# Neighbour rows of the lower levels' stride-1 convolutions: two crossed 64x64 products on one map in place of one 128x128 product on a shifted second map

## The chip, the cores and the metric

One Trainium2 chip, all 8 of its cores; each core runs the same program on its own inputs. The metric is the device time of the slowest core in microseconds. The kernel before takes 599.02 us (median of 3 runs, 598.41 to 599.6).

## The reference

`x` has 2 images of 64 channels, 128 x 128 pixels, float32. The output is `x` after two additions: `x + L0(gn(x))`, then `x + L1(gn(x))`, where `gn` normalizes groups of channels.

`L0` is a small encoder and decoder. A basic block is two 3x3 convolutions with an addition:

```
def basic_block(x, w1, w2, stride=1, ds=None):
    out = relu(conv3(x, w1, stride) * BN_S)
    out = conv3(out, w2, 1) * BN_S
    identity = conv1x1(x, ds, stride) * BN_S if ds is not None else x
    return relu(out + identity)
```

Level 0 (128 x 128) has two blocks, e0b0 and e0b1. Level 1 (64 x 64, "half") has e1b0, whose first convolution has stride 2 and which has a 1x1 shortcut, and e1b1. Level 2 (32 x 32, "quarter") has e2b0 and e2b1 in the same way. Two 2x2 transposed convolutions, dec0 and dec1, lead back up with additions of the earlier maps. `L1` is a deformable 3x3 convolution, whose offsets come from another 3x3 convolution. All convolutions have 64 channels in and out (the offsets' has 18 out). The change touches the six 3x3 convolutions with stride 1 of levels 1 and 2: e1b0c2, e1b1c1, e1b1c2, e2b0c2, e2b1c1 and e2b1c2.

## The kernel before

Four cores share an image. Each core computes the whole of `L0` of its image and then its own 32 rows of `L1`.

**Layout.** A map of 64 channels lies in SBUF as pairs of rows: partitions 0 to 63 (`LO`) hold the channels of the even row of a pair, partitions 64 to 127 (`HI`) those of the odd row. A column of zeros stands on each side, a pair of zeros above and below (`HX`, `HT` for the half level, `QX`, `QT` for the quarter level). One product with 128 x 128 weights then yields both output rows of a pair. Of the three rows that each output row needs, two lie in its own pair: these are the **main** products, one for each kernel column `kx`. The third is the odd row of the pair above, for the even output row, and the even row of the pair below, for the odd one. These are the **beside** products. In the kernel before they read a second map (`HXB`, `HTB`, `QXB`, `QTB`; `hx_beside` and so on in the trace), in which the needed rows are written with a shift: `LO` holds the even output row's neighbour, `HI` the odd one's. Its 128 x 128 weights then have two 64 x 64 blocks on the diagonal and zeros elsewhere.

**Stages.** First the level-0 layers (lines 700 to 870), then the lower levels in order of layers (lines 877 to 889), the decoder (line 800), the offsets' convolution and the sampling. A layer of the half level has 4 tiles of 8 pairs (512 columns, one PSUM bank), one of the quarter level 2 tiles of 8 pairs (256 columns).

**PE.** `halving` (line 754) makes the stride-2 convolutions, 9 products per tile (line 764). `plain` (line 769) makes the stride-1 ones: it waits until the previous layer's tile t has been taken out of PSUM (`emptied`, line 772), does 3 main products (line 777), in e1b0c2 and e2b0c2 2 products for the shortcut (line 784), waits for the previous layer's tile t + 1 (line 787), since the beside products reach one pair into it, and does 3 beside products (line 789). The products are float32, and each stands in the trace as two MATMUL records with a LDWEIGHTS record each. PE works through them in program order.

**ACT.** `relu_tiles` (line 1149) takes a tile out of PSUM in three operations: the main map (line 1155) and the two halves of the beside map (lines 1156 and 1157); only the third raises the semaphore that PE waits on. It does so for all layers but e1b1c2 and e2b1c2, which DVE takes in `add_relu_tiles` (line 1490, 1493), into the main map alone.

**POOL.** After the last level-0 product it clears the eight maps of the lower levels (line 1804), and ACT waits for that before its first tile (line 1242). Then it clears the offsets' map (line 1806), for which SP waits (line 612) before it loads the ramps (line 615).

**The host** lays the weights out: `by_pairs` (line 1919) for the level-0 layers and for the six, in `w3` with the slots `MAIN` and `BESIDE`.

Of the kernel before, what the change touches and what calls it, by code (L numbers as in the profile page):

```python
# [22 lines left out]
P = 128  # L23
BN_S = float(1.0 / np.sqrt(1.0 + 0.001))
IMAGES, CH, H0, W0 = 2, 64, 128, 128
# [5 lines left out]
K = 3  # L31
TAPS = K * K
PAIRS = H0 // 2
X_HALO = 2
# [5 lines left out]
V1, V2, V3, V4 = range(TERMS)  # L40
INNER, OUTER = (V2, V3), (V4, V1)
MAIN, BESIDE = range(2)
CHUNK = 8
CHUNKS_OF = PAIRS // CHUNK
STEPS_OF = CHUNKS_OF * len(PAIRED)
# [4 lines left out]
BESIDE_RING = 3  # L50
RING_PAIRS = TERM_RING * CHUNK
V_BANKS = BANKS // 2


PLAIN = ["e1b0c2", "e1b1c1", "e1b1c2", "e2b0c2", "e2b1c1", "e2b1c2"]
# [11 lines left out]
HALF, QUART = Level(H0 // 2, 4), Level(H0 // 4, 2)  # L67
# [110 lines left out]
def build(nc, x, w4, w3, w3h, wds, wdec, woff, boff, wdef, wtaps, gmat, ident, mask_table, sel, rampc, selg, places, rownums,  # L178
          out):
    es = ExitStack()  # L180
    with es:
# [38 lines left out]
        X = m("xm", [P, PAIRS + 2 * X_HALO, W0 + 2])  # L220
# [35 lines left out]
        def small_map(name, level):  # L256
            return in_v(name, [P, level.pairs + 2, level.side + 2])

        HX, HXB = (small_map(n, HALF) for n in ("hx", "hx_beside"))
        HT, HTB = (small_map(n, HALF) for n in ("ht", "ht_beside"))  # L260
        QX, QXB, QT, QTB = (small_map(n, QUART) for n in ("qx", "qx_beside", "qt", "qt_beside"))
        assert in_v.at <= V_END

        raw = Map(S_AT)("raw", [P, PAIRS, W0])
# [62 lines left out]
        def sem(name):  # L327
            return E(nc.semaphore(name))
# [32 lines left out]
        act_tiles = sem("act_tiles")  # L361
# [76 lines left out]
        RELU, IDENT = ACT.Relu, ACT.Identity  # L438
        LO, HI = slice(0, CH), slice(CH, P)
# [4 lines left out]
        def tile_of(at, level):  # L444

            return by_rows(bank(at)[:, 0:level.step * level.side], level.side)
# [35 lines left out]
        def inner_rows(t, level, tile):  # L482

            return t[:, 1 + level.step * tile:1 + level.step * (tile + 1), 1:1 + level.side]
# [210 lines left out]
        def _(pe):  # L695
# [6 lines left out]
            def main_products(n, v, to, start):  # L702

                i, first = n // CHUNKS_OF, n % TERM_RING * CHUNK
                if n % CHUNKS_OF == 0:
                    pe.wait_ge(u_made, i + 1)
                pe.wait_ge(main_made[v], n + 1)
                settled(pe)
                pe.matmul(by_rows(to, PAIR_W), u4[:, i, v, MAIN, :], terms[:, v, first:first + CHUNK, :], start=start, stop=False,  # L709
                          skip_group_check=True)  # L710
# [55 lines left out]
                                           skip_group_check=True)  # L766
                    mm.then_inc(pe_tiles, 1)

            def plain(layer, src, src_beside, level, prev, shortcut=None, halo=0):
                for t in range(level.tiles):  # L770
                    at = PE_AT[layer] + t
                    emptied(prev, t + 1)
                    bank_free(at)
                    r0, o = 1 + level.step * t, tile_of(at, level)
                    layer_weights = w3s[:, PLAIN.index(layer)]
                    for kx in range(K):
                        pe.matmul(o, layer_weights[:, kx, MAIN, :], src[:, r0:r0 + level.step, kx:kx + level.side],  # L777
                                  start=kx == 0, stop=False, skip_group_check=True)
                    if shortcut is not None:

                        for kind in range(2):
                            first = halo + 2 * level.step * t + kind
                            rows = shortcut[:, first:first + 2 * level.step - 1:2, 1:2 * level.side:2]
                            pe.matmul(o, wdss[:, 0 if level is HALF else 1, kind, :], rows, start=False, stop=False,  # L784
                                      skip_group_check=True)

                    emptied(prev, min(t + 2, level.tiles))
                    for kx in range(K):
                        mm = pe.matmul(o, layer_weights[:, kx, BESIDE, :], src_beside[:, r0:r0 + level.step, kx:kx + level.side],  # L789
                                       start=False, stop=kx == K - 1, skip_group_check=True)  # L790
                    mm.then_inc(pe_tiles, 1)

# [82 lines left out]
                settled(pe)  # L875

            halving("e1b0c1", X, HALF, X_HALO, x_ready)
            plain("e1b0c2", HT, HTB, HALF, "e1b0c1", X, X_HALO)
            plain("e1b1c1", HX, HXB, HALF, "e1b0c2")
            plain("e1b1c2", HT, HTB, HALF, "e1b1c1")  # L880
            halving("e2b0c1", HX, QUART, 1, lambda t: emptied("e1b1c2", HALF.tiles // QUART.tiles * (t + 1)))
            plain("e2b0c2", QT, QTB, QUART, "e2b0c1", HX, 1)
            plain("e2b1c1", QX, QXB, QUART, "e2b0c2")
            plain("e2b1c2", QT, QTB, QUART, "e2b1c1")
            emptied("e2b1c2", QUART.tiles)
            deconv("dec0", QX, QUART, 1)
            pe.wait_ge(dve_tiles, DVE_AT["dec0"] + 4)
# [220 lines left out]
        def _(act):  # L1108
            def norm(c):
                act.activation(x_rows(X, CHUNK * c, CHUNK)[:, :, 1:1 + W0], x_raw[:, CHUNK * c:CHUNK * (c + 1)], IDENT,  # L1110
                               bias=gn[:, 10:11], scale=gn[:, 9:10]).then_inc(normed, 1)

            def terms_below(n):

                p, at = n % CHUNKS_OF, n % TERM_RING * CHUNK
                for v in range(TERMS):
# [29 lines left out]
                    rows = x_rows(X, CHUNK * p, CHUNK)[:, :, 1:1 + W0]  # L1146
                    act.activation(rows, rows, RELU).then_inc(x_relu, 1)  # L1147

            def relu_tiles(layer, dst, dst_beside, level):

                for t in range(level.tiles):
                    at = PE_AT[layer] + t
                    act.wait_ge(pe_tiles, at + 1)
                    src, cols, first = tile_of(at, level), slice(1, 1 + level.side), level.step * t
                    act.activation(inner_rows(dst, level, t), src, RELU, scale=BN_S)
                    act.activation(dst_beside[LO, first + 2:first + 2 + level.step, cols], src[HI], RELU, scale=BN_S)
                    act.activation(dst_beside[HI, first:first + level.step, cols], src[LO], RELU, scale=BN_S).then_inc(act_tiles, 1)

            def relu_tmp(layer, tiles):
                for t in tiles:  # L1160
# [79 lines left out]
                if n > 0:  # L1240
                    relu(n - 1)
            act.wait_ge(half_borders, 1)
            relu_tiles("e1b0c1", HT, HTB, HALF)
            relu_tiles("e1b0c2", HX, HXB, HALF)
            relu_tiles("e1b1c1", HT, HTB, HALF)
            relu_tiles("e2b0c1", QT, QTB, QUART)
            relu_tiles("e2b0c2", QX, QXB, QUART)
            relu_tiles("e2b1c1", QT, QTB, QUART)
            relu_tmp("dec0", range(4))
            act.wait_ge(shift_made, 1)  # L1250
            for n in range(HALF.tiles):
# [534 lines left out]
        @block.gpsimd  # L1786
        def _(pool):

            pool.memset(zeros[:], 0.0)
            for t in (X, S):  # L1790
                pool.memset(t[:, 0:X_HALO, :], 0.0)
                pool.memset(t[:, X_HALO + PAIRS:, :], 0.0)
                ins = pool.memset(x_rows(t, 0, PAIRS)[:, :, 0:W0 + 2:W0 + 1], 0.0)
            ins.then_inc(borders, 1)


            for part in range(2):
                conv_terms(pool, 0, part)


            pool.wait_ge(even_made, STEPS_OF)
            settled(pool)
            for t in (HX, HXB, HT, HTB, QX, QXB, QT, QTB):
                ins = pool.memset(t[:], 0.0)
            ins.then_inc(half_borders, 1)
            pool.memset(offs[:], 0.0).then_inc(offs_cleared, 1)

            pool.wait_ge(final_rows, HALF.tiles)
            settled(pool)
            pool.memset(odd_pairs[:, :, 0:OWN_PAD], 0.0)  # L1810
            pool.memset(odd_pairs[:, :, OWN_PAD + W0:], 0.0).then_inc(own_borders, 1)

            split_offsets(pool, 1)

            def save_x():

                for par, half in enumerate((LO, HI)):
                    pool.dma_start(x1d[:, par:H0 - 1 + par:2, :], x_rows(X, 0, PAIRS)[half, :, 1:1 + W0]).then_inc(x1_out, 16)
                    pool.dma_start(x1o[:, par:OWN - 1 + par:2, :], own_raw[half, X_HALO:X_HALO + OWN // 2, :]).then_inc(x1_out, 16)
                pool.wait_ge(x1_out, 64)  # L1820

            pool.wait_ge(own_picked, PICKS)
            pool.wait_ge(flag_set, 1)
            wanted = pool.value_load(flag[0:1, 0:1], min_val=0, max_val=1)
            with pool.If(wanted > 0):
                save_x()
            pool.nop().then_inc(x_saved, 1)

            pool.wait_ge(x1_in, 16 * 4)
            settled(pool)  # L1830
            pool.memset(val[:, VAL_RING - 1], 0.0).then_inc(val_cleared, 1)
# [84 lines left out]
    return t  # L1916


def by_pairs(taps):

    w = np.zeros((2, CH, K, 2, 2, CH), np.float32)
    for row_in in range(2):
        for row_out in range(2):
            w[row_in, :, :, MAIN, row_out] = taps[:, row_in - row_out + 1]
    w[0, :, :, BESIDE, 0] = taps[:, 0]
    w[1, :, :, BESIDE, 1] = taps[:, 2]
    return w.reshape(P, K, 2, P)


# [69 lines left out]
```

## Time and profile before

| | us |
|---|---|
| median of 3 runs (lowest, highest) | 599.02 (598.41, 599.6) |
| span of the profiled execution (slowest core) | 596.6 |
| median of the runs less that span | 2.4 |
| PE busy | 540.3 (91%) |
| PE weight loads, which overlap its products | 301.0 (50%) |
| DVE busy | 336.2 (56%) |
| ACT busy | 261.5 (44%) |
| POOL busy | 25.9 (4%) |

The time of the profiled execution is given as its span alone, from the first to the last instruction of the slowest core; the timed runs also contain what lies around it, and the table has the difference. In the views of the trace, PE is the matrix product and PEld its weight load. Busy time is added up over instructions. A product's duration holds the time to stream its columns and the way through the array, and the next one starts before it has ended, so the distance from start to start is what a product costs in a row of products. "128*128 128x512" is the size of the weights and the partitions x elements of the result. "Idle before" is the time that the engine stood still before these instructions, with what ended it.

### The profile page before, as it was taken

To read this page: it belongs to the slowest core of one execution; us is meant where nothing else is said; L and a number is where in the kernel's file an instruction comes from. 1 tells how busy PE (TensorE), PEld (TensorE's weight loads), DVE (VectorE), ACT (ScalarE), POOL (GpSimd) and SP (SyncE) were. 2 spreads that over 40 slices of the span, in tenths; PEclk is the share of its full clock that TensorE was granted. 3 is DMA by queue.
4 is the path that set the end of the run, shared out by engine and by line. 5 is a ranking of instruction groups with operands and counts; after the bars stand their busy time and mean duration, and the time that the engine had idled before them with its cause. 6 is when DMAs were issued, how large, how long until landed. Compare 5 with 4: busy or idle time off the path is not lost.

```text
span 596.6 us, 5668 instructions; the slowest of 8 cores (593.1 to 596.6 us)
## 1 busy us (share of the span) xinstructions
PE 540.3 (91%) x1766; PEld 301.0 (50%) x1766; DVE 336.2 (56%) x580; ACT 261.5 (44%) x341; POOL 25.9 (4%) x33
## 2 busy tenths in 40 slices
PE   0799999999999999999999999985896779989996
PEld 0564344434344443444444446842643568877884
DVE  3787787788876778630003911059737775666310
ACT  0265554444556444522222311338329775685110
POOL 4000000000000000043000000000002100000000
PEclk9999999999999999999999999999796787999888
DMA  8500640000000000460000000000310000000001
GB/s 233 162 2 0 203 127 2 0 1 0 1 1 1 0 2 0 143 218 5 1 0 1 0 1 0 0 1 1 73 30 16 15 2 1 0 16 1 18 21 22
DMA packets 12886, 19.67 MB, mean 33 GB/s; under 512 B 9274, under 2 KB 10394, under 8 KB 11576
## 3 DMA queue, kind: packets, MB, share of 16 engines
q1 hardware_dynamic: 12568, 17.71, 10.3%
q10 hardware_dynamic: 288, 1.57, 1.0%
q8 instruction: 18, 0.29, 0.2%
q14 instruction: 12, 0.10, 0.1%
HBM read 16.71 MB, written 1.49 MB: 31 GB/s over the span
## 4 chain that ended last, share of the span: by engine, by line
PE 82%; DVE 6%; ACT 5%; issue 3%; DMA 2%; SPq 0%; POOLq 0%; DVEq 0%; ACTq 0%
PE psum L717 19%; PE psum L709 18%; PE psum L764 7%; PE psum L789 7%; PE psum L777 6%; PE psum L1007 6%; PE psum L961 5%; PE psum L817 3%; DMA x_raw<-x 2%; ACT dist L1276 2%; PE psum L846 2%; PE psum L800 2%; PE psum L919 2%; PE psum L983 2%; PE psum L784 2%
## 5 line engine op out<-in xcount | busy, mean ns | idle before, releaser
L717 PE MATMUL psum<-terms_beside,u 128*128 128x512 f32 x256 | 126.5, 596 | 4.8 <-issue 4.6
L709 PE MATMUL psum<-terms,u 128*128 128x512 f32 x256 | 125.7, 593 | 0.9 <-DVE terms L1448 0.5
L717 PEld LDWEIGHTS psum<-terms_beside,u 128*128 128x128 f32 x256 | 47.4, 190 | 70.4 <-issue 70.3
L709 PEld LDWEIGHTS psum<-terms,u 128*128 128x128 f32 x256 | 48.3, 190 | 62.0 <-issue 60.6
L1122 ACT ACTIVATE terms_beside<-terms 64x2048 f32<-64x2048 f32 x24 | 45.8, 1908 | 60.4 <-DVE terms L1448 60.4
L961 PE MATMUL psum<-hat,win 128*128 128x144 f32 x256 | 48.4, 328 | 5.3 <-DVE hat L1656 2.7
L961 PEld LDWEIGHTS psum<-hat,win 128*128 128x128 f32 x256 | 42.5, 207 | 12.4 <-issue 10.8
L1276 ACT ACTIVATE dist<-psum 128x1024 f32<-128x1024 f32 x36 | 36.8, 1030 | 21.4 <-PE psum L919 21.2
L846 PE MATMUL psum<-zeros 128*128 128x256 f32 x100 | 28.6, 443 | 16.3 <-DMA x_raw<-x 16.3
L1503 DVE SCALAR_TENSOR_TENSOR xm<-xm,raw 128x2048 f32<-128x2048 f32 x4 | 8.9, 2287 | 60.5 <-PE psum L789 60.5
L1646 DVE TENSOR_SCALAR dist<-dist 128x1024 f32<-128x1024 f32 x36 | 26.5, 735 | 25.9 <-ACT dist L1276 25.6
L1448 DVE TENSOR_TENSOR terms<-xm 128x512 f32<-128x512 f32 x64 | 39.9, 686 | 1.5 <-ACT xm L1110 1.5
L1448 DVE TENSOR_TENSOR terms<-sm 128x512 f32<-128x512 f32 x64 | 39.9, 687 | 0.0
L1459 DVE COPY terms_beside<-terms 64x2048 f32<-64x2048 f32 x24 | 29.3, 1223 | 18.5 <-PE psum L717 17.3
L1007 PE MATMUL psum<-val,wdefs 128*128 128x256 f32 (+3 forms) x120 | 37.9, 448 | 0.0
L1470 DVE TENSOR_TENSOR psum<-mid,psum 128x512 f32<-128x512 f32 x32 | 22.3, 696 | 24.3 <-ACT mid L1133 23.9
L1147 ACT ACTIVATE xm<-xm 128x1024 f32<-128x1024 f32 x16 | 17.0, 1061 | 41.9 <-DVE xm L1483 41.9
L846 PEld LDWEIGHTS psum<-zeros 128*128 128x128 f32 x100 | 22.6, 230 | 21.5 <-issue 17.8
L764 PE MATMUL psum<-xm,w3hs 128*128 128x512 f32 x72 | 33.3, 621 | 0.0
L919 PE MATMUL psum<-offs,sels 128*128 128x384 bf16 (+2 forms) x120 | 25.9, 341 | 6.1 <-ACT dist L1283 3.0
L1259 ACT ACTIVATE val<-psum 128x432 f32<-128x432 f32 (+3 forms) x30 | 13.7, 472 | 26.9 <-PE psum L961 15.9
L1656 DVE TENSOR_TENSOR hat<-dist 128x512 f32<-128x512 f32 x36 | 25.0, 695 | 0.4
(178 smaller groups left out, 663.0 us busy)
## 6 DMA issues: line engine op xcount, KB each, us to landing
raw<-x SPq DMA_DIRECT2D x4, 1024.0 KB, 11.6
x_raw<-x SPq DMA_DIRECT2D x3, 1024.0 KB, 11.6
w3s<-w SPq DMA_DIRECT2D x1, 2304.0 KB, 15.0
later_w4s<-w ACTq DMA_DIRECT2D x1, 1152.0 KB, 6.9
w3hs<-w3h SPq DMA_DIRECT2D x1, 1152.0 KB, 7.7
x_raw<-x SPq DMA_DIRECT2D x2, 512.0 KB, 15.9
out<-outt SPq DMA_DIRECT2D x6, 128.0 KB, 2.8
woffs<-woff SPq DMA_DIRECT2D x1, 576.0 KB, 16.9
```

The costliest lines, as they stand in the source:

```text
L709: pe.matmul(by_rows(to, PAIR_W), u4[:, i, v, MAIN, :], terms[:, v, first:first + CHUNK, :], start=start, stop=False, skip_group_check=True)
L717: return pe.matmul(to, u4[:, n // CHUNKS_OF, v, BESIDE, :], terms_beside[:, n % BESIDE_RING, v, :], start=False, stop=True, skip_group_che ...
L764: mm = pe.matmul(tile_of(at, level), w3hs[:, HALVING.index(layer), kx, kind, :], rows, start=kx == 0 and kind == 0, stop=kx == K - 1 and k ...
L777: pe.matmul(o, layer_weights[:, kx, MAIN, :], src[:, r0:r0 + level.step, kx:kx + level.side], start=kx == 0, stop=False, skip_group_check= ...
L789: mm = pe.matmul(o, layer_weights[:, kx, BESIDE, :], src_beside[:, r0:r0 + level.step, kx:kx + level.side], start=False, stop=kx == K - 1, ...
L846: pe.matmul(psum[:, IDLE_BANK, 0:TERMS * PAIR_W], zeros[:, 0:P], zeros[:], start=True, stop=True)
L919: mm = pe.matmul(to[:, row:row + rows], sels[:, 2 * n + axis, :], offs[:, r0:r0 + rows, strip:strip + 2, :], start=True, stop=True, skip_g ...
L961: mm = pe.matmul(dst[:, :, :, q:q + PS], win[s % 2][:, strip, i + 1, :], hats_, start=True, stop=True, skip_group_check=True)
L1007: mm = pe.matmul(to[:, :, q:q + rows], wdefs[:, k, :], samples, start=k == 0 and q == 0, stop=k == TAPS - 1, skip_group_check=True)
L1122: ins = act.activation(beside_terms(HI, n, 0, CHUNK), ring_terms(LO, at + 1, CHUNK), ACT.Copy)
L1276: act.activation(dist_at(s, n), psum[:, slot:slot + 2, :], ACT.Abs).then_inc(dist_abs, 1)
L1448: dve.tensor_tensor(terms[:, v, first:first + CHUNK, :], a, c, op).then_inc(main_made[v], 1)
```

## The change

The four beside maps go. `relu_tiles` writes the main map alone, in one operation per tile, which raises the semaphore. POOL clears four maps and not eight. In `plain` each beside product becomes two products of 64 x 64 on the main map: one reads partitions 0 to 63 of the pair below (`r0 + 1`) and adds to output partitions 64 to 127; the other reads partitions 64 to 127 of the pair above (`r0 - 1`) and adds to output partitions 0 to 63. The host crosses the two blocks of the weights, so that each lies on the partitions of its input. The waits, the order of the tiles, the main products and the shortcut stay, as do the level-0 layers.

```diff
+ABOVE_BELOW = 1
...
-        HX, HXB = (small_map(n, HALF) for n in ("hx", "hx_beside"))
-        HT, HTB = (small_map(n, HALF) for n in ("ht", "ht_beside"))
-        QX, QXB, QT, QTB = (small_map(n, QUART) for n in ("qx", "qx_beside", "qt", "qt_beside"))
+        HX, HT = (small_map(n, HALF) for n in ("hx", "ht"))
+        QX, QT = (small_map(n, QUART) for n in ("qx", "qt"))
...
                     emptied(prev, min(t + 2, level.tiles))
                     for kx in range(K):
-                        mm = pe.matmul(o, layer_weights[:, kx, BESIDE, :], src_beside[:, r0:r0 + level.step, kx:kx + level.side],
+                        pe.matmul(o[HI], layer_weights[LO, kx, ABOVE_BELOW, CH:P],
+                                  src[LO, r0 + 1:r0 + 1 + level.step, kx:kx + level.side],
+                                  start=False, stop=kx == K - 1, skip_group_check=True)
+                        mm = pe.matmul(o[LO], layer_weights[HI, kx, ABOVE_BELOW, 0:CH],
+                                       src[HI, r0 - 1:r0 - 1 + level.step, kx:kx + level.side],
                                        start=False, stop=kx == K - 1, skip_group_check=True)
                     mm.then_inc(pe_tiles, 1)
...
-            def relu_tiles(layer, dst, dst_beside, level):
+            def relu_tiles(layer, dst, level):
 
                 for t in range(level.tiles):
                     at = PE_AT[layer] + t
                     act.wait_ge(pe_tiles, at + 1)
-                    src, cols, first = tile_of(at, level), slice(1, 1 + level.side), level.step * t
-                    act.activation(inner_rows(dst, level, t), src, RELU, scale=BN_S)
-                    act.activation(dst_beside[LO, first + 2:first + 2 + level.step, cols], src[HI], RELU, scale=BN_S)
-                    act.activation(dst_beside[HI, first:first + level.step, cols], src[LO], RELU, scale=BN_S).then_inc(act_tiles, 1)
+                    src = tile_of(at, level)
+                    act.activation(inner_rows(dst, level, t), src, RELU, scale=BN_S).then_inc(act_tiles, 1)
...
-            for t in (HX, HXB, HT, HTB, QX, QXB, QT, QTB):
+            for t in (HX, HT, QX, QT):
                 ins = pool.memset(t[:], 0.0)
...
-def by_pairs(taps):
+def by_pairs(taps, crossed=False):
...
-    w[0, :, :, BESIDE, 0] = taps[:, 0]
-    w[1, :, :, BESIDE, 1] = taps[:, 2]
+    above, below = (1, 0) if crossed else (0, 1)
+    w[above, :, :, BESIDE, 0] = taps[:, 0]
+    w[below, :, :, BESIDE, 1] = taps[:, 2]
...
-        "w3": np.stack([by_pairs(by_in(n)) for n in PLAIN], 1),
+        "w3": np.stack([by_pairs(by_in(n), crossed=True) for n in PLAIN], 1),
```

The other lines of the diff leave the beside maps out of the calls of `plain` and `relu_tiles`.

## Rows read from the trace of the kernel before

**Rows 1.** Span and mean granted clock of the fastest and the slowest core.
```profile
core 4: 593.1 us, clock 0.964
core 6: 596.6 us, clock 0.957
```

**Rows 2.** The page: busy us and share of each engine.
```profile
PE 540.3 (91%) x1766; PEld 301.0 (50%) x1766; DVE 336.2 (56%) x580; ACT 261.5 (44%) x341; POOL 25.9 (4%) x33
```

**Rows 3.** Table by stage: start:end, length, busy of PE, PEld, DVE, ACT, POOL; clock; DMA.
```profile
294.60:363.80 69.20, 69.20 (x162) 30.18 (x161) 22.60 (x28) 16.07 (x27) 0.00 (x0) 1.00 0.00 1
363.80:391.40 27.60, 26.45 (x117) 21.48 (x115) 2.57 (x6) 6.87 (x18) 0.00 (x0) 1.00 0.00 0
```

**Rows 4.** Chain of waits in the lower levels: start, us, what.
```profile
294.79 2.58 PE psum L777 x6
...
299.19 2.58 PE psum L789 x6
...
379.41 1.30 PE psum L777 x6
380.71 0.05 issue
380.76 1.53 PE psum L789 x6
...
386.18 0.05 issue
386.23 1.53 PE psum L789 x6
...
390.37 0.02 issue
```

**Rows 5.** Lines L789, L1156, L1157: x count: min/median/max ns, first and last start, forms.
```profile
L789 PEld LDWEIGHTS psum<-ht_beside,w3s x48: 187/189/189, 298.6 to 362.9; 128*128 128x128 f32 x48
L789 PE MATMUL psum<-ht_beside,w3s x48: 590/592/593, 299.0 to 363.4; 128*128 128x512 f32 x48
L789 PE MATMUL psum<-hx_beside,w3s x24: 590/592/593, 325.1 to 342.7; 128*128 128x512 f32 x24
L789 PE MATMUL psum<-qt_beside,w3s x24: 377/378/454, 374.4 to 390.0; 128*128 128x256 f32 x24
L789 PE MATMUL psum<-qx_beside,w3s x12: 377/378/454, 380.8 to 384.5; 128*128 128x256 f32 x12
L1156 ACT ACTIVATE ht_beside<-psum x8: 594/596/597, 272.4 to 344.0; 64x512 f32<-64x512 f32 x8
L1157 ACT ACTIVATE qt_beside<-psum x4: 377/377/377, 369.0 to 385.7; 64x256 f32<-64x256 f32 x4
```

**Rows 6.** Timeline around 380: start us, us, engine, line, operation [idle before].
```profile
379.45 0.39 ACT L1155 ACTIVATE qx<-psum 128x256 f32<-128x256 f32 x1 [2.36 <-PE psum L789]
380.24 0.38 ACT L1157 ACTIVATE qx_beside<-psum 64x256 f32<-64x256 f32 x1
380.73 1.16 PEld L789 LDWEIGHTS psum<-qx_beside,w3s 128*128 128x128 f32 x6 [0.42 <-issue]
```

**Rows 7.** Timeline of POOL's clearing and the first tile taken by ACT.
```profile
263.75 1.97 POOL L1804 MEMSET hx_beside<- 128x2244 f32 x1
271.13 0.61 POOL L1804 MEMSET qt_beside<- 128x612 f32 x1
271.77 0.60 ACT L1155 ACTIVATE ht<-psum 128x512 f32<-128x512 f32 x1 [8.20 <-POOL qt_beside L1804]
```

**Rows 8.** Timeline of weight loads beside running products, from 322 on.
```profile
322.57 2.74 PE L777 MATMUL psum<-hx,w3s 128*128 128x512 f32 x6
323.00 0.19 PEld L777 LDWEIGHTS psum<-hx,w3s 128*128 128x128 f32 x1 [0.24 <-issue]
```

**Rows 9.** Small products elsewhere: L1057's load, and L1019 in the chain of waits.
```profile
L1057 PEld LDWEIGHTS psum<-far x2: 79/80/82, 464.0 to 464.0; 128*1 128x1 f32 x2
589.48 1.97 PE psum L1019 x18
```

More of the change, by code:

```diff
@@ L767, in halving, with plain @@
                     mm.then_inc(pe_tiles, 1)
-            def plain(layer, src, src_beside, level, prev, shortcut=None, halo=0):
+            def plain(layer, src, level, prev, shortcut=None, halo=0):
                 for t in range(level.tiles):
@@ L877, in _ @@
             halving("e1b0c1", X, HALF, X_HALO, x_ready)
-            plain("e1b0c2", HT, HTB, HALF, "e1b0c1", X, X_HALO)
-            plain("e1b1c1", HX, HXB, HALF, "e1b0c2")
-            plain("e1b1c2", HT, HTB, HALF, "e1b1c1")
+            plain("e1b0c2", HT, HALF, "e1b0c1", X, X_HALO)
+            plain("e1b1c1", HX, HALF, "e1b0c2")
+            plain("e1b1c2", HT, HALF, "e1b1c1")
             halving("e2b0c1", HX, QUART, 1, lambda t: emptied("e1b1c2", HALF.tiles // QUART.tiles * (t + 1)))
-            plain("e2b0c2", QT, QTB, QUART, "e2b0c1", HX, 1)
-            plain("e2b1c1", QX, QXB, QUART, "e2b0c2")
-            plain("e2b1c2", QT, QTB, QUART, "e2b1c1")
+            plain("e2b0c2", QT, QUART, "e2b0c1", HX, 1)
+            plain("e2b1c1", QX, QUART, "e2b0c2")
+            plain("e2b1c2", QT, QUART, "e2b1c1")
             emptied("e2b1c2", QUART.tiles)
@@ L1242, in _ @@
             act.wait_ge(half_borders, 1)
[L1243 to L1248, printed above, removed]
+            relu_tiles("e1b0c1", HT, HALF)
+            relu_tiles("e1b0c2", HX, HALF)
+            relu_tiles("e1b1c1", HT, HALF)
+            relu_tiles("e2b0c1", QT, QUART)
+            relu_tiles("e2b0c2", QX, QUART)
+            relu_tiles("e2b1c1", QT, QUART)
             relu_tmp("dec0", range(4))
```

## The prediction

> **What bounds the kernel now.** I first read the spans of all cores [rows 1]: the eight lie between 593.1 and 596.6 us, so one core speaks for all. The profiled core's span is 596.6 us; the three timed runs have a median of 599.02, that is 2.4 us around the span. I make the sum on durations of this execution and add it to 599.02. Runs of this kernel differ by 1.2 us, so about 0.2% is what a measurement can tell from no change; I use that bound throughout.
>
> Then the busy shares of the page [rows 2]: PE is busy 91% of the span and no other engine over 56%. The changed layers are six stride-1 convolutions of the lower levels. The table by stage [rows 3] shows them: in the 69.2 us from 294.6 on, PE is busy all 69.2, ACT 16.07 and DVE 22.60; in the next 27.6 us PE is busy 26.45. The granted clock is 1.00 in both, the 2.4 GHz level. The chain of waits [rows 4] consists, from 294.79 to 390.37, of nothing but PE rows and two gaps of 0.05 us. So here time is PE passes: six passes (three products of float32, two passes each) take 2.58 us with 512 columns and 1.30 us with 256. One pass T is 0.430 or 0.217 us. Whatever ACT, DVE or POOL do less is hidden unless a PE wait ends on it.
>
> **The work that goes.** Per tile two of ACT's three operations go, some 0.596 us each in a tile of the half level and 0.377 in one of the quarter level [rows 5]: 12 x 2 x 0.596 + 6 x 2 x 0.377 = 18.8 us of ACT. What hides them is PE: the main products (2.58 us) and, in the first layer of each level, the shortcut lie between a tile's end and the beside products that need its neighbour. In the half level ACT's three operations (three times 0.60 = 1.8 us) are done before 2.58 us have passed. In the quarter level without shortcut they are not: ACT's third operation starts at 380.24 and takes 0.38, and the beside products' first weight load starts at 380.73, 0.42 idle [rows 6]. With one operation ACT would be done at 379.84, before the main products are. The cost of each of these two waits is in the chain: the gap of 0.05 and then 1.53 instead of 1.30 us for six passes, 0.28 us [rows 4]. So **-0.56 us**, the whole gain that the copies can give.
>
> POOL clears four maps less (1.97 + 1.97 + 0.61 + 0.61 = 5.2 us of clearing) before ACT may write its first tile [rows 7]. ACT started at 271.77, when POOL was done, but PE was in the halving layer until 294.6 and needs that tile only then: 0. SP's load of the ramps, queued behind POOL's last clearing, is issued some 5 us earlier and is needed after 430 us: 0. POOL's and SP's next waits are far behind. DVE's part is untouched. The weights that are loaded have the same size. PE's waits stay the same in number and place. Without this cover (were ACT's three operations exposed in all 18 tiles) 18.8 us would be at stake; they are not.
>
> **The work that comes.** 54 beside products, 36 with 512 and 18 with 256 columns, 108 passes in all [rows 5], become 108 products of 64 x 64, 216 passes, each with a weight load of 64 rows and 64 columns. No row shows such a product, so I bound it. From above: each takes the time of a full one and runs alone, then every product costs 2T more: 36 x 0.860 + 18 x 0.433 = 38.8 us. From below: call A the product that reads partitions 0 to 63 and adds into the upper half of the output partitions, B the other; B's two passes run wholly beside A's, and cost nothing more; a gain too can't be excluded, if a pass of a quarter of the array streams faster (a rival below). I take the case between that the order of issue gives: A and B use different rows and different output partitions, but their passes come as A1 A2 B1 B2 A1 and so on. A2 can't start beside A1, which holds its rows; B1 can run beside A2, B2 beside the next A1. That is 2T per pair, as before, and one pass T more per tile, at whose ends A1 and B2 run alone: 12 x 0.430 + 6 x 0.217 = **+6.5 us**. Why this rather than the upper end: in every row of this trace PE starts passes as fast as the array can stream them, with weights loaded meanwhile (a load starts about every 0.43 us and takes 0.19 while the passes stand back to back [rows 8]), so nothing but the array's occupation holds the next pass. It is a choice, and the weakest step. The Trainium skill (TensorE: Matmul & The Clock Gate, Measured speedup vs the span model) gives products on different tiles a start only about 4 ns apart; by that the sum would have the 6.5 too, while a strictly serial array gives 38.8. No row of this trace can say which holds for float32 passes.
>
> The small loads themselves don't bind: L1019's products of 64 columns follow each other every 1.97/18 = 0.11 us with a full load each [rows 9], so two loads fit in a pass of 0.217.
>
> **The switches.** Each tile goes from full-array products to quarter ones and back: 36 times, less the last, after which PE waits for DVE anyway, 35. The price lies between 0 (the next pass streams right behind) and that of a pass that starts only after the previous has ended, which is the 0.28 us of the two gaps in [rows 4]: there no load was ahead and the array had run empty. The only other shape in the trace, 128 x 1 [rows 9], had waited for DVE and tells nothing. I take the upper end, as the only row in which passes don't overlap: a change of the array's division is likelier to let the pipeline run empty than not. Two of the 35 places are the gaps that I have already removed as waits, so it is 35 x 0.28 = **+9.8 us**. The Trainium skill (TensorEngine Tiling (Array Packing), Key Properties) states that a change of tiling mode drains TensorE; this rule speaks against the change, and this trace has no such change to compare. By it the sum has the 9.8; without it, none.
>
> Sum: -0.56 + 6.5 + 9.8 = +15.7, **614.7 us**, 2.6% slower. Nothing later gives it back: behind this stage come products on QX, which wait for its last tile. Both lists are one queue on PE, so 15.7 us go to the end undivided. The likeliest case's own range is 604.9 (switches free) to 618.
>
> **The rivals.**
> *The two products never overlap.* All 216 passes run one after another: 38.8 + 9.8 - 0.6 = +48.0, 647 us (637 with free switches). For it: passes here always run one by one, and both products add into one bank, on different partitions. Against it: nothing in the rows; rows and partitions are disjoint.
> *Overlap, but a load waits for the pass that holds its rows.* In the rows above loads run under passes on the same 128 rows [rows 8], which speaks against it; in a divided array it may differ. A load then costs between 0.080 (one column) and 0.189 us (128 columns) [rows 5, 9], I take the middle, 0.134, for 64: 108 x 0.134 = 14.5, 629 us. The Trainium skill (TensorE: Matmul & The Clock Gate, What overlaps and what doesn't) says that a load overlaps running products only when its row group differs; this trace's full-array loads disagree.
> *Nothing is lost.* Both switches and pass order are free: -0.56, 598.5 us, no change. Speaking for it, the chain has no idle place except those 0.28; against it, A1 needs B1 beside it though A2 stands between.
> *It is faster.* The other side needs one mechanism: a pass of a quarter of the array takes less than T, because fewer rows and columns are fed. With a share f of T, beside passes fall by 38.8 x (1 - f), the overhang is 6.5 x f and the switches 9.2 net. It gains from f under 0.65, that is a 512-column pass under 0.28 us; at f = 0.5 it is -19.4 + 3.2 + 9.2 = -7.0, 592 us. Against it: full-array passes cost by columns streamed (0.430 for 512, 0.217 for 256), and those stay the same.
> *The change doesn't do what it says*: the chip runs each small product as a full-array one with the rest idle. Then there is no overlap and no switch: +38.8 - 0.6, 637 us.
>
> **Chances.** The forecast 0.42, no overlap 0.30, loads exposed 0.10, full-array execution 0.02: slower by over 0.2% together 0.84. Nothing lost 0.10. Faster 0.06. The forecast is the likeliest case, 614.7, not a mean. The range must leave out no more than 2 in 10: it begins at 604, below the forecast with free switches, and ends at 648, above the serial case with all switches; outside lie "nothing lost" and "faster", 0.16.
>
> **What would show it.** In the changed profile the quarter products' passes on PE should be 216, with starts in pairs (A2 with B1) and a tile's three pairs of products spanning about 7T: 3.0 us in the half level, 1.5 in the quarter. If they span 12T, 5.2 and 2.6 us, the serial rival holds; 3.8 us or so in the half level, exposed loads. A gap before the first quarter pass and before the first full pass behind it shows the switch: 0.28 us each if right, none if wrong. ACT should have 36 operations less and end its tile before PE asks; POOL's clearing should be done some 5 us earlier, near 267, without effect. The granted clock should stay 1.00 through the stage; if it falls while quarter passes run, my T is wrong for it. A span of the stage from 294.6 to the decoder's first pass of other than 96.8 + 15.7 us puts the error in this stage; the same stage with another total puts it behind.

## The result and the profile after

The changed kernel takes 604.47 us (median of 4 runs, 604.03 to 605.15), the kernel before 599.11 in the same comparison: a ratio of 1.0091, with a 95% interval of 1.0078 to 1.0104. It is 5.4 us slower. The forecast was 15.7 us slower. The sign and the place were right, and two of the three terms were too large.

The page of the changed kernel has these busy times (against [rows 2]):

```profile
span 602.4 us, 5844 instructions; the slowest of 8 cores (599.2 to 602.4 us)
PE 544.5 (90%) x1874; PEld 291.6 (48%) x1874; DVE 336.1 (56%) x580; ACT 242.8 (40%) x305; POOL 21.0 (3%) x29
```

ACT has 36 instructions and 18.7 us less, POOL 4.9 us less and PE 108 passes more, as the change says. Yet PE's busy time rose by only 4.2 us: 216 small passes are about as busy as 108 full ones, since a busy moment of PE counts once, however many passes run in it.

The timeline of PE in the second tile of e1b0c2, from its first small products to the beginning of the next tile (start, us, engine, line, operation; L789 is the product of the lower neighbour rows, L792 the upper one):

```profile
307.33 0.64 PE L789 MATMUL psum<-ht,w3s 64*64 64x512 f32 x1
307.33 0.64 PE L792 MATMUL psum<-ht,w3s 64*64 64x512 f32 x1
307.81 0.59 PE L789 MATMUL psum<-ht,w3s 64*64 64x512 f32 x1
307.81 0.59 PE L792 MATMUL psum<-ht,w3s 64*64 64x512 f32 x1
...
309.52 0.59 PE L789 MATMUL psum<-ht,w3s 64*64 64x512 f32 x1
309.53 0.59 PE L792 MATMUL psum<-ht,w3s 64*64 64x512 f32 x1
310.05 0.30 PEld L777 LDWEIGHTS psum<-ht,w3s 128*128 128x128 f32 x2 [0.81 <-issue]
```

Each pass of the one starts with a pass of the other, within 0.01 us, from the very first: there is no pass that runs alone at either end. The weight load of the next full product shows the other matter. In the full rows a load runs some 0.43 us ahead of its pass [rows 8]. Here it has been idle for 0.81 us and starts only at 310.05, 0.52 us behind the last small pass, and its pass with it.

The same in the chain of waits (start, us, what), for a tile without shortcut (against [rows 4]):

```profile
324.78 2.77 PE psum L777 x6
327.55 0.57 PE psum L789
328.12 0.01 PE psum L792
328.13 0.42 PE psum L789
...
330.27 1.06 PE psum L777 x2
```

Six full passes take 2.77 us where they took 2.58, the first small pass adds 0.57 where a pass takes 0.43. That is 0.19 + 0.14 = 0.33 us for a tile's way back from the quarter products and into them (0.344 in the mean of all tiles, see below). The timeline of the same tile shows what these two are made of:

```profile
327.48 0.13 PEld L789 LDWEIGHTS psum<-hx,w3s 64*64 64x64 f32 x1 [0.76 <-issue]
327.48 0.64 PE L789 MATMUL psum<-hx,w3s 64*64 64x512 f32 x1
...
327.54 0.13 PEld L789 LDWEIGHTS psum<-hx,w3s 64*64 64x64 f32 x1
...
327.96 0.59 PE L789 MATMUL psum<-hx,w3s 64*64 64x512 f32 x1
...
329.68 0.59 PE L789 MATMUL psum<-hx,w3s 64*64 64x512 f32 x1
...
330.20 0.30 PEld L777 LDWEIGHTS psum<-hx,w3s 128*128 128x128 f32 x2 [0.81 <-issue]
330.20 1.13 PE L777 MATMUL psum<-hx,w3s 128*128 128x512 f32 x2
```

First, the load waits. The six full passes end at 327.55 and a pass lasts 0.59, so the last one started at 326.96 and its columns were in 0.43 later, at 327.39; the first small load starts 0.09 us after that, at 327.48. On the way back it is the same: 329.68 + 0.43 = 330.11, and the load starts at 330.20.

Second, the pass behind that load takes longer than 0.43 us until the next one starts: 0.48 for the small one (327.48 to 327.96), and 0.54 for the full one (1.13 us for two passes, less the 0.59 of the last), that is 0.05 and some 0.10 more. So a switch costs 0.14 us on the way in and 0.19 on the way back.

The second part goes with the width of the weights, 64 or 128 columns, and is as long as the distance of the two loads that start there (327.48 to 327.54; 0.30 us for two loads of 0.19, so 0.11). I take it for the load that otherwise runs under an earlier pass; no run varies it by itself.

The Trainium skill (TensorEngine Tiling (Array Packing), Key Properties) has the rule that a change of tiling mode drains TensorE. This trace agrees as far as that no load for the new division starts before the columns of the last pass are in; whether the array is empty by then can't be read from it, since the 0.09 us are less than the 0.16 us (0.59 less 0.43) by which the trace has a pass end behind its columns.

Since the clock is 1.00 throughout, one distance measures the whole stage: from the first main product of e1b0c2 to the decoder's first product. I call it **the stage**. Before it is 391.45 - 294.62 = 96.83 us (96.82 on cores 0 and 3). The rows after, on core 3:

```profile
295.50 2.74 PE L777 MATMUL psum<-ht,w3s 128*128 128x512 f32 x6
...
397.74 3.68 PE L804 MATMUL psum<-qx,wdecs 128*128 128x512 f32 x8 [1.10 <-DVE qx L1495]
```

It is 102.24 us, hence 5.42 more; core 0 has 102.25. The runs differ by 5.36 (by the interval, 4.7 to 6.2), so within that nothing is given back or lost behind the stage. The decoder's first product waits for DVE as long as before (1.10 us, 1.09 before), so the last switch is hidden. The table by stage has the same stretch:

```profile
295.50:397.70 102.20, 101.14 (x385) 43.66 (x383) 25.17 (x34) 7.70 (x15) 0.00 (x0) 1.00 0.00 0
```

PE's busy time in it is 5.49 us more than before (101.14 against 69.20 + 26.45 [rows 3]), so the switches count as busy and leave no idle gap on PE, unlike what the prediction says under "What would show it".

### The profile page after: what moved, and what is told of

Same layout as the page of the kernel before. It is cut to its first block, busy times and chain, and to the rows that moved or that the text cites. A ratio compares the mean times of both kernels' runs of the same rounds, so it can differ in the third digit from the quotient of the medians.

```text
span 602.4 us, 5844 instructions; the slowest of 8 cores (599.2 to 602.4 us)
## 1 busy us (share of the span) xinstructions
PE 544.5 (90%) x1874; PEld 291.6 (48%) x1874; DVE 336.1 (56%) x580; ACT 242.8 (40%) x305; POOL 21.0 (3%) x29
## 4 chain that ended last, share of the span: by engine, by line
PE 83%; DVE 7%; ACT 4%; issue 3%; DMA 3%; SPq 0%; POOLq 0%; DVEq 0%; ACTq 0%
PE psum L717 19%; PE psum L709 18%; PE psum L777 7%; PE psum L764 7%; PE psum L789 7%; PE psum L965 6%; PE psum L1011 6%; PE psum L821 3%; DMA x_raw<-x 3%; PE psum L850 2%; PE psum L923 2%; PE psum L804 2%; PE psum L784 2%; ACT dist L1278 1%; PE psum L843 1%
## 5 line engine op out<-in xcount | busy, mean ns | idle before, releaser
L1159 ACT ACTIVATE ht<-psum 128x512 f32<-128x512 f32 x8 | 4.8, 599 | 49.1 <-PE psum L764 29.5
```

## The experiments

Each kernel differs from the changed kernel, but for one that differs from the kernel before. The stage varies by some hundredths between cores, the time of a run by several tenths; so the verdicts rest on the stage. The kernel before had medians of 598.12 to 599.11 us in the comparisons, and e5_same_corner, e7_full_array and e10_two_apart were timed only twice. This table is worked out from the timelines (first main product and first decoder product, core 0):

| kernel | round trips into quarter products | stage, us | ratio to before (95% interval) |
|---|---|---|---|
| before | 0 | 96.82 | |
| changed | 18 | 102.25 | 1.0091 (1.0078 to 1.0104) |
| e1_twice | 36 | 108.46 | 1.0192 (1.0174 to 1.0210) |
| e2_two_tiles | 9 | 99.15 | 1.0028 (1.0019 to 1.0038) |
| e3_apart | 18 | 116.04 | 1.0318 (1.0299 to 1.0336) |
| e4_one_only | 18 | 102.12 | 1.0077 (1.0059 to 1.0095) |
| e5_same_corner | 18 | 140.79 | 1.0729 (1.0710 to 1.0748) |
| e6_full_rows | 18 | 102.30 | 1.0083 (1.0068 to 1.0098) |
| e7_full_array | 0 | 134.90 | 1.0638 (1.0605 to 1.0671) |
| e8_share | 0 | 96.25 | 0.9987 (0.9978 to 0.9996) |
| e9_by_layer | 5 | 97.78 | 1.0008 (0.9999 to 1.0017) |
| e10_two_apart | 18 | 102.36 | 1.0091 (1.0062 to 1.0120) |

### e1_twice: more switches

```diff
                     for kx in range(K):
+                        if kx == K - 1:
+                            emptied(prev, min(t + 2, level.tiles))
+                            beside(0)
+                            beside(1)
                         pe.matmul(o, layer_weights[:, kx, MAIN, :], src[:, r0:r0 + level.step, kx:kx + level.side],
...
-                    emptied(prev, min(t + 2, level.tiles))
-                    for kx in range(K):
...
+                    mm = beside(2)
```

> Each tile goes to quarter products and back twice instead of once: main 0, main 1, three neighbours... that is, the pairs of kx 0 and 1 now stand ahead of the last main product, the third pair at the end. The number of products is the same. Theory (a switch between full and quarter products costs about 0.17 us, a round trip 0.34, whatever stands between): 18 more round trips, 604.5 + 6.1 = 610.6 us. Rival 1 (the 5.4 us are spread over the quarter products, which stream 3 to 4% slower): the number of switches doesn't matter, 604.5. Rival 2 (a switch costs the 0.28 us of the prediction each way and something else gave time back): 604.5 + 18 x 0.56 = 614.6.

Measured: 610.05 us, stage 108.46, 6.21 more than the changed kernel for 18 more round trips, 0.345 each. The products are the same in kind and number, so what costs is the switch, not the small products. Both rivals fall (604.5 and 614.6).

### e2_two_tiles: fewer switches

```diff
-                for t in range(level.tiles):
...
+                for t in range(0, level.tiles, 2):
+                    main(t)
+                    main(t + 1)
+                    beside(t)
+                    beside(t + 1)
```

> Main products of two tiles, then the neighbour products of the same two: 9 round trips instead of 18, every product kept. Theory (0.34 us a round trip): 604.5 - 3.1 = 601.4 us. Rival 1 (quarter products slower in themselves): 604.5. A second rival is that holding back the first tile's end makes ACT late for the next layer: then a new PE wait of up to 0.5 us per layer in the quarter level, 601.4 + 1.5 = 602.9.

Measured: 600.24 us, stage 99.15, 3.10 less for 9 fewer, 0.344 each. No new wait appears. With the three kernels on one line, a switch costs 0.172 us in the mean of both ways, and the last one is hidden, because PE then waits for DVE: 96.25 + 0.172 x 35 = 102.27 for the changed kernel (102.25 measured), 96.25 + 0.172 x 17 = 99.17 here (99.15), 96.25 + 0.172 x 71 = 108.46 (108.46). The 96.25 is the stage of e8_share, without the two PE waits and without switches.

### e3_apart: pairs torn apart

```diff
                     for kx in range(K):
                         pe.matmul(o[HI], layer_weights[LO, kx, ABOVE_BELOW, CH:P],
...
+                    for kx in range(K):
                         mm = pe.matmul(o[LO], layer_weights[HI, kx, ABOVE_BELOW, 0:CH],
```

> All three products of the lower neighbour rows (rows 0 to 63 of the array) first, then all three of the upper ones (rows 64 to 127), the same products otherwise. Theory A (each quarter works through its own products, and PE starts a product ahead of earlier ones of another quarter): they still overlap wholly, 604.5 us. Theory B (products start in program order, so only neighbours in the order overlap): the three of one quarter run alone for 5 or 6 passes before the others can begin, 12 x 5 x 0.43 + 6 x 5 x 0.217 = 32.3 us more, 636.8 us.

Measured: 617.42 us, stage 116.04, 13.8 more than the changed kernel. Neither theory holds. PE's timeline of one tile (L789 the lower, L793 the upper products):

```profile
330.06 1.50 PE L789 MATMUL psum<-hx,w3s 64*64 64x512 f32 x3
...
330.98 0.64 PE L793 MATMUL psum<-hx,w3s 64*64 64x512 f32 x1
331.40 0.59 PE L789 MATMUL psum<-hx,w3s 64*64 64x512 f32 x1
331.46 0.59 PE L793 MATMUL psum<-hx,w3s 64*64 64x512 f32 x1
```

In the program all six lower passes stand ahead of the upper ones. Two run alone (330.06 and 0.48 later), then the first upper pass starts at 330.98 beside the third, ahead of the lower passes of 331.40, 331.83 and 332.26. So PE does start a pass ahead of earlier ones that wait for another quarter, but of three at most here. Two passes T late per tile are 12 x 0.86 + 6 x 0.43 = 12.9 of the 13.8 us; the remaining 0.9 is the 0.05 us by which the upper passes stand behind the lower ones, 18 times. One pass earlier, at 330.54, four lower passes were waiting, and the upper one didn't start.

### e4_one_only: one product of each pair

```diff
-                        mm = pe.matmul(o[LO], layer_weights[HI, kx, ABOVE_BELOW, 0:CH],
-                                       src[HI, r0 - 1:r0 - 1 + level.step, kx:kx + level.side],
-                                       start=False, stop=kx == K - 1, skip_group_check=True)
```

> The upper neighbour products are left out (the output rows that need the row above lack that part); the lower ones stay. Theory (the second product of a pair is free): 604.5 us as with both. Rival (the second slows the first, or its loads do): faster by what it costs; if the quarter products' passes were slowed by a tenth by their partner, 6 x 0.04 x 12 + 6 x 0.02 x 6 = 3.6 us less, 600.9.

Measured: stage 102.12 against 102.25. The second product of a pair costs at most 0.13 us in all 54 pairs together. The time is 603.27 us and the interval of its ratio overlaps with that of the changed kernel. What lies in the 1 us between the medians isn't in the stage. The kernel before was 0.4 us lower in this comparison too (598.72 against 599.11); for the rest I have no cause. The timeline shows the lower passes alone at the same distance as in pairs, and loads under passes on the same rows:

```profile
326.76 2.79 PE L789 MATMUL psum<-hx,w3s 64*64 64x512 f32 x6
327.24 0.13 PEld L789 LDWEIGHTS psum<-hx,w3s 64*64 64x64 f32 x1 [0.30 <-issue]
327.67 0.13 PEld L789 LDWEIGHTS psum<-hx,w3s 64*64 64x64 f32 x1 [0.30 <-issue]
```

2.79 us less the way of the last pass (0.59) are five distances, 0.44 with the first one's 0.05 in them. A load of 64 columns takes 0.13 us, and the passes don't wait for it. That disposes of the rival of exposed loads between small passes, and of the "faster" one: a pass on a quarter of the array isn't shorter than a full one. The Trainium skill (TensorE: Matmul & The Clock Gate, What overlaps and what doesn't) lets a load overlap running products only when its row group differs from theirs. These rows disagree.

### e5_same_corner: both products on one quarter

```diff
-                        mm = pe.matmul(o[LO], layer_weights[HI, kx, ABOVE_BELOW, 0:CH],
-                                       src[HI, r0 - 1:r0 - 1 + level.step, kx:kx + level.side],
+                        mm = pe.matmul(o[HI], layer_weights[LO, kx, ABOVE_BELOW, CH:P],
+                                       src[LO, r0 + 1:r0 + 1 + level.step, kx:kx + level.side],
...
```

> The second product of each pair is a second copy of the first (same rows, same columns of the array), in place of the upper one: the lower rows' part is added twice and the upper one's is missing. Theory (only different rows and columns of the array overlap, two products on one quarter stand in line): 12 passes a tile, 604.5 + 36 x 0.860 + 18 x 0.433 = 643.3 us, and the stage from the first main product to the decoder's first, 102.24 us in the changed kernel, is 141.0. Rival (pairs of small products overlap whatever they hold): 604.5.

Measured: 642.06 us (643.3 expected), stage 140.79 (141.0 expected). On one quarter the passes stand in line, 0.86 us for two:

```profile
329.50 1.02 PE L792 MATMUL psum<-ht,w3s 64*64 64x512 f32 x2
330.36 1.02 PE L789 MATMUL psum<-ht,w3s 64*64 64x512 f32 x2
331.22 1.02 PE L792 MATMUL psum<-ht,w3s 64*64 64x512 f32 x2
```

So the 38.8 us of the serial rival were a right price (38.54 measured between the two stages), for a case that didn't occur.

### e6_full_rows: all rows, half of the columns

```diff
-                        pe.matmul(o[HI], layer_weights[LO, kx, ABOVE_BELOW, CH:P],
-                                  src[LO, r0 + 1:r0 + 1 + level.step, kx:kx + level.side],
+                        pe.matmul(o[HI], layer_weights[:, kx, ABOVE_BELOW, CH:P],
+                                  src[:, r0 + 1:r0 + 1 + level.step, kx:kx + level.side],
...
```

and in the same way for the other product.

> Both products of a pair read all 128 partitions, with the zeros of the weights on the half that isn't wanted, and write 64 output partitions each: 128 rows x 64 columns in place of 64 x 64, the same result. Theory (rows held in common put products in line): 643 us, stage 141 us. Rival 1 (different columns are enough to overlap): 604.5, stage 102.2. Both theories expect the switch to cost the same 0.34 us a round trip.

Measured: 603.63 us, stage 102.30. My theory falls and the rival holds: two products on all 128 rows, with different data, overlap when they hold different columns. Whether different rows alone would be enough, with the same columns, no run here shows.

```profile
328.21 0.59 PE L789 MATMUL psum<-hx,w3s 128*64 128x512 f32 x1
328.21 0.14 PEld L789 LDWEIGHTS psum<-hx,w3s 128*64 128x64 f32 x1 [0.29 <-issue]
328.21 0.59 PE L792 MATMUL psum<-hx,w3s 128*64 128x512 f32 x1
```

The price of the switch is the same as with 64 x 64 products: the stage is 0.05 us longer for 35 switches. Both products of a pair add into one bank at the same time, on different partitions. The Trainium skill (PSUM — Partial Sum Buffer, PSUM bank collisions raise a hardware error) allows this for different column tiles; this trace agrees.

### e7_full_array: two full products, no switch

```diff
...
+                        pe.matmul(o, layer_weights[:, kx, ABOVE_BELOW, :], src[:, r0 + 1:r0 + 1 + level.step, kx:kx + level.side],
+                                  start=False, stop=False, skip_group_check=True)
+                        mm = pe.matmul(o, layer_weights[:, kx, ABOVE_BELOW, :], src[:, r0 - 1:r0 - 1 + level.step, kx:kx + level.side],
...
```

They take the place of the two small products.

> The two neighbour products of a pair as full 128 x 128 products on the one map, one of the pair below and one of the pair above, with both blocks of the crossed weights in each (so each output row also gets a neighbour part that isn't its own; the amount of work on PE is that of two full products). No change of the array's division anywhere. Theory (the switches cost 0.344 us a round trip, full passes stand in line): stage from the first main product to the decoder's first = 96.26 + 38.8 = 135.1 us, 5.7 us less than the 140.8 of the run with two products on one quarter, which has the same number of passes in line and 18 round trips; time 637. Rival (no price on the switch; passes of quarter products are longer): 140.8 and 642.

Measured: 636.32 us, stage 134.90. It is 5.89 us below e5_same_corner, with as many passes in line; 35 switches at 0.172 are 6.0. So a second pair of kernels, with twelve passes a tile in place of six, gives nearly the same price of the switch (0.168).

### e8_share: the gain of shorter copies alone

This one starts from the kernel before:

```diff
-                    act.activation(inner_rows(dst, level, t), src, RELU, scale=BN_S)
-                    act.activation(dst_beside[LO, first + 2:first + 2 + level.step, cols], src[HI], RELU, scale=BN_S)
+                    main = act.activation(inner_rows(dst, level, t), src, RELU, scale=BN_S)
+                    if level is QUART:
+                        main.then_inc(quarter_main, 1)
+                    else:
+                        act.activation(dst_beside[LO, first + 2:first + 2 + level.step, cols], src[HI], RELU, scale=BN_S)
...
+            def quarter_rows_above(layer, dst, dst_beside):
+                for t in range(QUART.tiles):
+                    dve.wait_ge(quarter_main, QUART.tiles * SHARED.index(layer) + t + 1)
+                    first = 1 + QUART.step * t
+                    dve.tensor_copy(dst_beside[LO, first + 1:first + 1 + QUART.step, 1:1 + QUART.side],
+                                    dst[HI, first:first + QUART.step, 1:1 + QUART.side]).then_inc(quarter_above, 1)
```

In the quarter level PE waits for DVE's copy as well as for ACT's.

> The kernel before, with its second maps and full products, but in the quarter level DVE copies one of the two shifted halves from the main map while ACT does the other. No product and no switch changes, so it measures the gain of shorter copies alone. Theory (two PE waits of 0.28 us go): the stage from the first main product to the decoder's first falls from 96.82 to 96.26 us, and the time from 599.0 to 598.5. Rival (the new wait for DVE arrives no earlier than ACT's third copy did): 96.8 and 599.0.

Measured: 597.62 us against 598.45, a ratio of 0.9987 (0.9978 to 0.9996), stage 96.25, 0.57 less than before. The timeline at the place of the first of the two waits (against [rows 6]):

```profile
379.76 0.38 ACT L1165 ACTIVATE qx_beside<-psum 64x256 f32<-64x256 f32 x1
379.76 0.29 DVE L1507 COPY qx_beside<-qx 64x256 f32<-64x256 f32 x1 [3.23 <-ACT qx L1160]
380.25 1.25 PEld L794 LDWEIGHTS psum<-qx_beside,w3s 128*128 128x128 f32 x6
380.44 1.46 PE L794 MATMUL psum<-qx_beside,w3s 128*128 128x256 f32 x6
```

The loads are no longer idle before the beside products, and six passes take 1.46 us and not 1.53. It is the only kernel here that is faster than the kernel before and the changed one.

### e9_by_layer: as few switches as the order allows

```diff
+                beside_first = layer == "e1b1c1"
...
+                for products in (beside, main) if beside_first else (main, beside):
+                    for t in range(level.tiles):
+                        products(t)
```

`main` and `beside` hold the products of one tile; in e1b1c1 the `start` and `stop` flags and the semaphore change places with them.

> The changed kernel with all main products of a layer ahead of all its neighbour products, and in e1b1c1 the other way round, so that two layers share a switch: 5 round trips between full and quarter products instead of 18, all products kept. Theory (0.344 us a round trip, from 36, 18 and 9 of them): stage 96.05 + 5 x 0.344 = 97.8 us, time 599.0 + 1.0 = 600.0. Rival (holding whole layers back makes PE wait for ACT at the layers' borders): a wait of about 0.6 us at up to three borders, stage 99.5, time 601.7.

Measured: 599.32 us against 598.45, a ratio of 1.0008 (0.9999 to 1.0017), which can't be told from no change; stage 97.78, where 96.25 + 0.172 x 9 = 97.80. The rival falls: with no more than 0.02 us left over there is no room for its waits, and in the chain the twelve main passes of a whole layer stand with nothing between.

```profile
379.23 0.21 PE psum L798
...
381.17 2.79 PE psum L779 x12
383.97 0.36 PE psum L798
384.33 0.21 PE psum L798
```

Twelve full passes take 2.79 us (2.60 without a switch) and the first small one 0.36 (0.22): 0.33 us a round trip, with 256 columns as with 512.

### e10_two_apart: how far PE looks ahead

```diff
-                    for kx in range(K):
+                    for kx in range(2):
                         pe.matmul(o[HI], layer_weights[LO, kx, ABOVE_BELOW, CH:P],
...
+                    for kx in range(2):
+                        mm = pe.matmul(o[LO], layer_weights[HI, kx, ABOVE_BELOW, 0:CH],
...
```

followed by one product of each kind for kx 2.

> The order lower 0, lower 1, upper 0, upper 1, lower 2, upper 2 in place of strict pairs. With three and three apart the first upper pass started two passes late, beside the third lower pass and ahead of the last three. Theory (PE starts a pass ahead of up to three waiting ones of another quarter): here the first upper pass has only three to overtake, so it starts with the first lower one, stage 102.2 us, 604 us in all. Rival (only one product, two passes, can be overtaken): it starts two passes late again, 12 x 0.86 + 6 x 0.43 = 12.9 us more, stage 115.1.

Measured: 603.61 us, stage 102.36. The first upper pass starts 0.02 us behind the first lower one, though three lower passes stand ahead of it:

```profile
298.98 0.64 PE L789 MATMUL psum<-ht,w3s 64*64 64x512 f32 x1
299.00 0.64 PE L793 MATMUL psum<-ht,w3s 64*64 64x512 f32 x1
299.46 0.59 PE L789 MATMUL psum<-ht,w3s 64*64 64x512 f32 x1
```

Together with e3_apart: three waiting passes are overtaken, four or five are not. Whether the limit is in passes or in instructions with their loads, these two kernels don't tell.

## Why the prediction was wrong

**What bounds the kernel: right.** The stage is a row of PE passes, its growth of 5.42 us is the growth of the whole (5.36) within the interval, and nothing behind it gives any back.

**The work that goes, -0.56 us: right.** With the copies shortened in the quarter level alone, and nothing else changed on PE (e8_share), it is -0.57 us in the stage. That ACT's 18.7 us, POOL's earlier end and SP's earlier load are worth nothing more is shown by the same sum: in the changed kernel, where all of it goes, 96.25 us and the switches leave no rest.

**The overhang, +6.5 us: wrong, it is 0.** The failed step is "A2 can't start beside A1, which holds its rows; B1 can run beside A2, B2 beside the next A1", with the order of issue as the order of starts. A2 does wait for A1, but B1 doesn't wait behind A2: it starts 0.00 to 0.01 us after A1, and a tile's pairs span 6T, not 7T. So "PE works through them in program order", as it stands ahead of the prediction, doesn't hold for products on different quarters. With B left out the stage is the same to 0.13 us (e4_one_only). e3_apart and e10_two_apart show the cause: PE starts passes ahead of up to three waiting ones, and in the changed kernel B1 has one to overtake.

**The switches, +9.8 us: the mechanism right, the size wrong.** A change of the array's division does hold the next pass back, but a switch costs 0.172 us in the mean, 35 of them 6.0. The failed step is the price of 0.28 us, taken from the only gap in the rows. This line stands just ahead of that gap in the kernel before:

```profile
379.25 1.46 PE L777 MATMUL psum<-qx,w3s 128*128 128x256 f32 x6
```

The passes end at 380.71 and one lasts 0.38, so the last started at 380.33 and its columns were in at 380.55. The load starts at 380.73 [rows 6], 0.18 us behind them, where at a switch it starts 0.09 behind. The 0.09 us between are what the wait for ACT, whose copy ended at 380.62, adds; that is worked out and not tested by itself. The other 0.10 us of the gap are the same as on the way back to full products (0.10), and on the way in they are only 0.05, as the weights have 64 columns. So the upper end of my price range was the price of another event. The price varies neither with the columns streamed nor with whether the small products have 64 or 128 rows, but with the direction.

The sum by measured terms is -0.57 + 0 + 6.0 = +5.4, against the +15.7 on record. The measured 604.47 lies close to the 604.9 that I gave for "switches free", yet for another reason: there it was 6.5 of overhang and no switches, in fact it is 6.0 of switches and no overhang. That it lies inside the range, 0.5 us above its lower end, is luck: two errors of mine have one sign, and the range began near a sum that was made of other terms. A small misreading beside these: not in every row do passes follow as fast as 0.430 us; the four passes of a shortcut in the half level take some 0.46 each, in both kernels.

**The rivals.** No overlap: its price is right (e5_same_corner, e7_full_array), its condition isn't met. Exposed loads: no, loads of 0.13 us run under passes of the same quarter; only behind a switch does a load seem to show, with 0.05 or 0.10 us. Nothing lost: right for the pairs, wrong for the switches. Faster: a pass of a quarter or half of the array takes the full 0.43 us. Full-array execution: no, the rows have the form 64*64 and run in pairs.

## What to carry to other kernels

Two small products that hold different columns of the array run side by side at the price of one, if no more than three passes stand between them in the program. Count the changes between full and divided array, and price these, not the small products: here 0.14 us on the way in and 0.19 on the way back. Group the divided products: 36, 18, 9 and 5 round trips cost 12.2, 6.0, 2.9 and 1.5 us here. And before work is moved to the engine that bounds a stage, look at how much of the removed work was ever waited for: 0.57 of 18.7 us, which a free engine could take as well.

## What was not expected of the hardware

PE doesn't start passes strictly in the order of the program: a pass of another quarter overtook three waiting ones (e3_apart, e10_two_apart). Two products on the same 128 rows but different columns, each with its own data, overlap wholly (e6_full_rows, stage 102.30 against 102.25). A pass of 64 x 64 takes the same 0.43 us as one of 128 x 128, though its weight load takes 0.13 in place of 0.19. The way from the full array to the divided one costs less (0.14 us) than the way back (0.19).
